# The scan's input product and its fix-up move from VectorE to GpSimd, with two buffers for the product and one for vv

## The diff under test

The product, the fix-up and the memset become an emit_dbx on GpSimd, between its vv halves. VectorE waits for its event (dbxr) and starts with the scan. There are two dbx tiles instead of one, and one vv tile instead of two. A second event (scc) after VectorE's copy of the carry releases the fix-up of the next step.

```diff
-    vv = [tsb(f"vv{j}", [P, NDT * T], BF16) for j in range(2)]
+    vv = tsb("vv", [P, NDT * T], BF16)
...
-    dbx = [tsb(f"dbx{j}", [P, NST * T], BF16) for j in range(1)]
+    dbx = [tsb(f"dbx{j}", [P, NST * T], BF16) for j in range(2)]
...
                     for dt in range(h * 8, h * 8 + 8):
-                        j = g.tensor_tensor(vv[par][:, dt * T:(dt + 1) * T],
+                        j = g.tensor_tensor(vv[:, dt * T:(dt + 1) * T],
                                             delta[dt % 8][:],
                                             xc[par][:, dt * T:(dt + 1) * T], OP.mult)
...
+                def emit_dbx(dt):
+                    jd = i * NDT + dt
+                    if jd >= 2:
+                        ev.wait(g, f"scan_{jd - 2}")
+                    ev.wait(g, f"dA_{jd}")
+                    j = g.tensor_tensor(
+                        dbx[jd % 2][:].rearrange("p (n t) -> p n t", n=NST),
+                        vv[:, dt * T:(dt + 1) * T].unsqueeze(1)
+                        .broadcast_to([P, NST, T]),
+                        brep[par][:].rearrange("p (n t) -> p n t", n=NST),
+                        OP.mult)
+                    g.drain()
+                    if k > 0:
+                        ev.wait(g, f"scc_{jd - 1}")
+                        j = g.tensor_tensor(
+                            fixb[:],
+                            dA[jd % 2][:].rearrange("p (n t) -> p n t", n=NST)[:, :, 0],
+                            scar[:, dt * NST:(dt + 1) * NST],
+                            OP.mult)
+                        g.drain()
+                        j = g.tensor_tensor(
+                            dbx[jd % 2][:].rearrange("p (n t) -> p n t", n=NST)[:, :, 0],
+                            dbx[jd % 2][:].rearrange("p (n t) -> p n t", n=NST)[:, :, 0],
+                            fixb[:], OP.add)
+                    j = g.memset(dA[jd % 2][:]
+                                 .rearrange("p (n t) -> p n t", n=NST)[:, :, 0:1], 0.0)
+                    j = g.drain()
+                    ev.inc(j, "gc", 1)
+                    ev.mark(f"dbxr_{jd}", "gc")
+
                 if i + 1 < n_iters:
                     emit_xcast(g, i + 1)
                 vhalf(0)
+                emit_dbx(0)
+                emit_dbx(1)
                 if i > 0:
                     emit_y1st(g, i - 1)
+                for dt in range(2, 8):
+                    emit_dbx(dt)
                 vhalf(1)
+                for dt in range(8, NDT):
+                    emit_dbx(dt)
...
                     if dt % 8 == 0:
-                        ev.wait(v, f"vH_{i}_{dt // 8}")
                         ev.wait(v, f"zsil_{i}_{dt // 8 * 8 + 7}")
                     jd = i * NDT + dt
-                    ev.wait(v, f"dA_{jd}")
-                    jx = v.tensor_tensor(
-                        dbx[0][:].rearrange("p (n t) -> p n t", n=NST),
...
+                    ev.wait(v, f"dbxr_{jd}")
...
                     jx = v.tensor_copy(
                         scar[:, dt * NST:(dt + 1) * NST],
                         hc[:].rearrange("p (n t) -> p n t", n=NST)[:, :, T - 1])
+                    jx = ev.inc(jx, "vc", 1)
+                    ev.mark(f"scc_{jd}", "vc")
                     v.drain()
```

More of the change, by code:

```diff
@@ L769, in _ @@
                     if dt % 8 == 0:
-                        ev.wait(v, f"vH_{i}_{dt // 8}")
                         ev.wait(v, f"zsil_{i}_{dt // 8 * 8 + 7}")
                     jd = i * NDT + dt
-                    ev.wait(v, f"dA_{jd}")
-                    jx = v.tensor_tensor(
-                        dbx[0][:].rearrange("p (n t) -> p n t", n=NST),
[L776 to L794, removed]
+                    ev.wait(v, f"dbxr_{jd}")
                     HT = NST * T // 2
                     jx = v.tensor_tensor_scan(hc[:, 0:HT], dA[jd % 2][:, 0:HT],
-                                              dbx[0][:, 0:HT], 0.0, OP.mult, OP.add)
+                                              dbx[jd % 2][:, 0:HT], 0.0, OP.mult, OP.add)
                     jx = v.tensor_tensor_scan(hc[:, HT:], dA[jd % 2][:, HT:],
-                                              dbx[0][:, HT:], 0.0, OP.mult, OP.add)
+                                              dbx[jd % 2][:, HT:], 0.0, OP.mult, OP.add)
                     jx = ev.inc(jx, "vc", 1)
```

## What the kernel has to compute

```python
dA = jnp.exp(delta[..., None] * A)
dBx = (delta * xc)[..., None] * B_in[:, :, None, :]

def step(h, inp):
    dA_t, dBx_t, C_t = inp
    h = dA_t * h + dBx_t
    y_t = jnp.einsum('bdn,bn->bd', h, C_t)
    return (h, y_t)
h0 = jnp.zeros((b, d_inner, d_state), dtype=x.dtype)
_, ys = jax.lax.scan(step, h0, (dA.transpose(1, 0, 2, 3), dBx.transpose(1, 0, 2, 3), C.transpose(1, 0, 2)))
y = ys.transpose(1, 0, 2) + D_param * xc
y = y * jax.nn.silu(z)
```

## Where the time went without the edit

| | |
|---|---|
| time, median of 2 runs | 7,675.28 us (7,655.54 to 7,695.01) |
| time of the profiled execution | 7,659.31 us |
| span of its slowest core | 7,656.2 us (cores from 7,540.9) |
| busy, share of the span: VectorE (DVE) | 4,745.6 us, 62% |
| TensorE (PE) | 3,642.1 us, 48% |
| ScalarE (ACT) | 3,087.9 us, 40% |
| GpSimd (POOL) | 519.9 us, 7% |

### Profiler output for the unedited kernel

The page is one execution under the profiler, slowest core; times in us unless marked ns, Lnnn a source line. Parts: engine busy times, 40 slices in busy tenths (PEclk is TensorE's granted clock), DMA queues, the critical chain, the costliest instruction groups (busy, mean ns, idle before and its releaser), DMA issues. The chain is left out here.

```text
span 7656.2 us, 62807 instructions; the slowest of 8 cores (7540.9 to 7656.2 us)
## 1 busy us (share of the span) xinstructions
PE 3642.1 (48%) x18720; PEld 1909.8 (25%) x18720; DVE 4745.6 (62%) x3817; ACT 3087.9 (40%) x7223; POOL 519.9 (7%) x514
## 2 busy tenths in 40 slices
PE   3325426244262342533425335253300888867888
PEld 2223313123032230322313213132100232222223
DVE  1000989889898898998999889998894000000000
ACT  3332545455454544545545455454531212222221
POOL 0100000100001000010001000010001000010000
PEclk9998757667576675766757656576655978778788
DMA  5984224132241332413324133241203322233333
GB/s 112 155 153 138 94 56 138 61 100 94 56 135 70 94 94 56 137 65 97 97 59 141 69 84 99 57 141 70 73 14 68 104 77 85 77 78 105 105 99 94
DMA packets 591514, 707.66 MB, mean 92 GB/s; under 512 B 421471, under 2 KB 421471, under 8 KB 552272
## 3 DMA queue, kind: packets, MB, share of 16 engines
q1 hardware_dynamic: 561136, 608.48, 26.5%
q0 software_dynamic: 30048, 95.17, 7.4%
HBM read 707.33 MB, written 71.84 MB: 102 GB/s over the span
## 5 line engine op out<-in xcount | busy, mean ns | idle before, releaser
L714 ACT ACTIVATE dA<-delta,a_sb 128x256 f16<-128x256 f32 x4096 | 1662.3, 494 | 1168.8 <-DVE hc L798 1165.7
L591 PE MATMUL ps_xz<-xT,w1s_r 128*128 128x256 bf16 x8192 | 1062.5, 293 | 365.7 <-ACT xc L668 197.9
L796 DVE TENSOR_TENSOR_SCAN hc<-dA,dbx 128x2048 bf16<-128x2048 f16 x256 | 1132.7, 4425 | 19.4 <-issue 1.0
L798 DVE TENSOR_TENSOR_SCAN hc<-dA,dbx 128x2048 bf16<-128x2048 f16 x256 | 1132.6, 4424 | 0.0
L774 DVE TENSOR_TENSOR dbx<-vv,brep 128x4096 bf16<-128x4096 bf16 x256 | 587.5, 2295 | 662.0 <-ACT dA L714 629.8
L591 PEld LDWEIGHTS ps_xz<-xT,w1s_r 128*128 128x128 bf16 x8192 | 838.3, 105 | 561.6 <-issue 395.4
L384 PE MATMUL ps_wo<-wout_r,ybuf 128*128 128x512 bf16 x1024 | 418.3, 563 | 1127.8 <-DVE ybuf L821 789.9
L576 PE MATMUL ps_tr<-ident,x_bf 128*128 128x128 bf16 x256 | 68.5, 268 | 1301.4 <-ACT xT L653 1259.4
L607 PE MATMUL ps_xz<-xT,win_r 128*128 128x256 bf16 x2048 | 415.8, 382 | 413.8 <-ACT zsil L676 226.2
L807 DVE TENSOR_TENSOR hc<-hc,crep 128x4096 bf16<-128x4096 bf16 x256 | 597.4, 2333 | 20.7 <-issue 2.0
L1031 PE MATMUL ps_oB<-w_r,h_sb 128*128 128x512 bf16 x2048 | 536.9, 413 | 83.9 <-DMA w_r<-w2T_scr 71.0
(11 more groups left out here) (115 smaller groups left out, 3645.8 us busy)
## 6 DMA issues: line engine op xcount, KB each, us to landing
w1s_r<-win1s_scr SPq DMA_DIRECT2D x256, 1024.0 KB, 5.1
w_r<-w2T_scr SPq DMA_DIRECT2D x512, 256.0 KB, 3.1
win_r<-winT_scr SPq DMA_DIRECT2D x256, 256.0 KB, 3.0
wout_r<-woutT_scr SPq DMA_DIRECT2D x256, 256.0 KB, 3.5
win1s_scr<-p_stage SPq DMA_DIRECT2D x64, 256.0 KB, 3.5
brep<-bc_scr POOLq DMA_DIRECT2D x16, 1024.0 KB, 9.6
crep<-bc_scr POOLq DMA_DIRECT2D x16, 1024.0 KB, 14.2
out<-outsb SPq DMA_DIRECT2D x32, 512.0 KB, 3.6
```

Of the source, the lines that this page charges most:

```text
L591: jx = t.matmul(pst[:], w1s_ring[jj % 2][:, (k4 * NKD + kt) * P:(k4 * NKD + kt + 1) * P], xT[par][:, kt * TE + 1 + k4:kt * TE + 1 + k4 + T ...
L714: jx = s.activation(da_t[:, n * T:(n + 1) * T], delta[dt % 8][:], AF.Exp, scale=a_sb[:, dt * NST + n:dt * NST + n + 1])
L796: jx = v.tensor_tensor_scan(hc[:, 0:HT], dA[jd % 2][:, 0:HT], dbx[0][:, 0:HT], 0.0, OP.mult, OP.add)
L798: jx = v.tensor_tensor_scan(hc[:, HT:], dA[jd % 2][:, HT:], dbx[0][:, HT:], 0.0, OP.mult, OP.add)
```

## On the chip

Run time went up by 14.9%.

The kernel after takes 8,780.59 us, median of 11 runs (8,734.37 to 8,815.26), the kernel before 7,656.42 us, median of 10 runs. The ratio is 1.149, 95% interval 1.145 to 1.153: 1,124 us slower. The forecast had the direction; its 9,850 us, and its range from 9,000 us, were too high.

The account below looks back on a forecast made before the run. VectorE was taken to set the pace between 700 and 5,900 us, in turns with GpSimd. 7,675 + 2,125 (steps) + 50 to 375 (iteration ends), low end taken: 9,850 us; range 9,000 to 10,700, 8 chances in 10.

Parts of the forecast that it names:

- A step is a sum, not a maximum: VectorE and GpSimd take turns, one instruction each, so a step is 15.3 + 10 + about 1 = 26.3 us against 18.0.
- Sixteen times that width is about 10 us: GpSimd's 4,096-wide product, estimated from 0.63 us for each 128x256 product, takes about 10 us a step.
- About 1 us for the fix-up and the memset: The fix-up and the memset, moved to GpSimd, add about 1 us to each step.
- 15.3 us against 18.0 us: VectorE's busy time in each of the 256 steps: 18.0 us before, about 15.3 us staying after the change.
- Bounce, replication, delta, vv and the first product follow one another, 40 us or more; 25 us an iteration: Between iterations this chain takes 40 us or more, VectorE covers 15; 25 us by 15 iterations is 375 us.
- The strongest way to the other side: An all-bfloat16 product runs under the scans: 690 us go, 375 come back, about 7,360 us; faster by over 2%: 0.04.

## Looking back

### Why the direction was right and the size was not

**The main cause.** VectorE and GpSimd take turns, one whole instruction each: VectorE's scans, its 16-wide copy, and its sums and products of SBUF tiles all wait for a GpSimd product that started first. The move gave GpSimd a product of 7.9 us for one that took VectorE 2.3 us, and VectorE stood still inside its next instruction meanwhile: a scan of 4.42 us took 12.13 us beside it. The steady step is a sum, VectorE's own 15.54 us and 7.71 us of standing still, 23.25 us, where the kernel before had 18.52 us. The steady step's 4.73 us more would be 1,211 us over 256 steps, and the kernel became 1,124 us slower, 8,781 us for 7,656. With the same products made on GpSimd for nobody, on top of the kernel before, the time rose by 1,614 us, though no engine waited for an event of theirs. With a DMA copy in the product's place and all waits kept, the scans went back to 4.43 us and the kernel took 7,333 us, 1,448 us less, of which at most some 250 us are due to the copy's being 3 us shorter than the product (an estimate). So it is the product's instruction on GpSimd that costs, and not the wait for it. The turns have an exception: VectorE's additions of an SBUF tile to a result in PSUM ran wholly inside GpSimd's products 40 times in the run with the fix-up back on VectorE, and took 0.68 or 0.69 us each, as alone. The Trainium skill, in "SBUF — State Buffer", section "SBUF: two separate sides", says that the two engines share a pair of ports under an exclusive lock, which whoever starts first keeps for the whole instruction; VectorE needs it for an instruction with two SBUF inputs or in a 2-port mode (both of its ports on one tensor). By that rule the scan, with two SBUF inputs, would wait for the product's end, and the trace agrees (7.71 of 7.92 us); so do the additions, with one SBUF input each.

**"A step is a sum, not a maximum": right.** It was read from the trace before, where a product of 256 elements on GpSimd stood beside each VectorE instruction. It decided the direction.

**"Sixteen times that width is about 10 us": the term that failed.** 0.63 us for 256 elements was scaled by 16. Measured: 7.93 us in the median, of which VectorE felt 7.71. The two points give about 1.9 ns an element and 0.15 us a product once, if the float32 operand of the smaller one makes no difference, which no run tested. The forecast named a fixed part as possible and didn't take it out. 2.3 us a step are 590 of the step's error of 914 us. The Trainium skill, in "GPSIMD Engine Reference", section 2.1, gives about 2.5 cycles an element as the floor for two inputs, and in section 1 a clock of 1.2 GHz; that makes an estimate of 8.5 us, nearer than the scaled number. It is no floor here: the measured 7.93 us is below it.

**"About 1 us for the fix-up and the memset": wrong, it was nothing.** They take their turns between VectorE's multiplication with C and its sums, and the gaps there are enough: the sums after them still take 1.22 and 0.69 us, as alone. 256 us. With them back on VectorE the step grew by 0.61 us and the kernel took 8,820 us, not measurably more.

**"15.3 us against 18.0 us": VectorE's busy time without the gaps between its instructions.** The steps were 18.52 us apart before and 15.54 us would have been left; 70 us of error. In sum 8.3 us a step were forecast, 2,125 us; the steady steps give 4.73 us, 1,211 us, and with the steps that differ and the ends of the iterations the stage grew by 1,130 us.

**"Bounce, replication, delta, vv and the first product follow one another, 40 us or more; 25 us an iteration": the chain is there, the price is 6.6 us.** From the bounce's issue to the first scan:

```profile
2668.24 0.56 POOL L523 DMA_DIRECT2D bc_scr<-bcsb  x1 [0.66 <-issue]
...
2685.20 0.42 DVE L837 TENSOR_TENSOR ybuf<-gtmp,zsil 128x256 bf16<-128x256 f32 x1
...
2686.35 2.07 ACT L734 ACTIVATE delta<-dtrep,bdt_sb,wdt_sb 128x256 f32<-128x256 f32 x4 [39.55 <-DMA dtrep<-bc_scr]
...
2693.74 5.05 POOL L545 TENSOR_TENSOR vv<-delta,xc 128x256 bf16<-128x256 f32 x8 [20.76 <-ACT delta L738]
...
2700.23 7.93 POOL L556 TENSOR_TENSOR dbx<-vv,brep 128x4096 bf16<-128x4096 bf16 x1 [1.44 <-ACT dA L750]
...
2706.94 2.48 DVE L417 TENSOR_SCALAR x_bf<-y1pre,lncol 128x1024 bf16<-128x1024 f32 x2 [16.61 <-ACT lncol L453]
...
2709.78 4.42 DVE L810 TENSOR_TENSOR_SCAN hc<-dA,dbx 128x2048 bf16<-128x2048 f16 x1 [0.35 <-POOLq L577]
```

The bounce, the transfer of B, C and dt to DRAM that the replication reads back, is now issued 10.7 us before the iteration's last scan ends in most iterations, before the change about 67 us. The chain is 41.5 us, and VectorE has 24 us between its last sum and the scan. But the kernel before stopped in the same place, for the layer norm (its scans stood 32.0 us apart there, now 38.6, means of 15), and the product that runs in the gap costs VectorE no turn, while the forecast counted it among the 256. Of the 375 us that 25 us would make, 98 came; the forecast of 9,850 us held 50 of them.

**The strongest way to the other side, "an all-bfloat16 product runs under the scans, about 7,360 us", didn't happen.** The product after has bfloat16 operands only, and the scan waits for it as it waited for the one with a float32 operand. With a copy in place of the product, so with nothing of the product's turn left, the kernel took 7,333 us, but that this is near 7,360 is luck: the rival took 375 us off its gain at the ends of the iterations, where the run lost about 70 (36.8 us between scans for 32.0); the run lost about 310 in three or four steps of each iteration that then wait for ScalarE's dA, which the rival didn't have. Freeing VectorE of this work gained no more than 323 us in the one run that did it.

**The range began too high.** Its low end, 9,000 us, is 1,325 us above the time before, 5.2 us a step, which leaves the product and the fix-up together no less than 5.2 + 18.0 - 15.3 = 7.9 us and the ends of the iterations nothing. One measured width can't tell a fixed part from a rate, so the range should have reached to a product of 7 us.

**Open:** what decides which instructions take turns. Beside GpSimd's products VectorE's instructions with both inputs in SBUF waited, and so did two with one such tile (the 16-wide copy, and the layer norm's scaling: 4.55 us for 0.81); the addition that reads PSUM and SBUF didn't, nor did the memset, which reads nothing (0.07 us, 50 times inside a product that nobody waited for). No run changed one operand alone, and no GpSimd instruction other than a tensor_tensor was tried beside VectorE's long ones.

### What to carry to other kernels

Before moving work from VectorE to GpSimd, look in the trace for a stretch in which both run: if a VectorE instruction is longer there by what a GpSimd instruction takes, the two don't overlap, and the move pays only if GpSimd is faster at it, or runs while VectorE waits for something else or does work that was seen not to wait (here the additions that read PSUM). Small GpSimd operations between VectorE instructions can be free (the 16-wide fix-up), a long one in front of a critical instruction costs its whole length. Compare busy time with the work that was there: a group whose mean grew from 4.4 to 7.5 us on the same shape is a wait that no list of waits shows.

### What the runs showed of the hardware that was not expected

- The wait for a turn stands inside the duration of the waiting instruction, on both engines: VectorE's 16-wide fix-up shows 7.87 us beside a product, GpSimd's shows 2.32 us beside VectorE's multiplication, against 0.18 and 0.22 us alone. So VectorE's share rose from 62% to 67% of the span while it had less to do.
- The turn is per instruction and not per element: beside GpSimd products of 2,048 elements, VectorE instructions of 256 to 2,048 elements all grew by the same 3.68 or 3.69 us.
- VectorE's 16-wide copy with a single input (0.18 us alone) waits as well: 3.78 us beside a product of 2,048 elements, and up to 7.94 us beside one of 4,096.
- VectorE's addition of a PSUM and an SBUF operand (128x512, float32 out) doesn't take turns: 0.68 or 0.69 us inside GpSimd products of 2,048 and of 4,096 elements, which are not longer for it.
